# A selective scan over tiles of four states by 32 channels instead of two states by 64

### What does this kernel compute?

```python
for i in range(4):                                   # N_LAYERS
    h = rms(x, norm_w[i])                            # x: 4 x 512 x 256
    xi, z = split(einsum('bld,ed->ble', h, W_in[i])) # 512 channels each
    xc = silu(conv_b[i] + causal_conv4(xi, conv_w[i]))
    delta, Bm, Cm = split(einsum('bld,ed->ble', xc, W_x[i]), [64, 80])
    delta = softplus(einsum('blr,dr->bld', delta, W_dt[i]) + b_dt[i])
    deltaA = exp(delta[..., None] * -exp(A_log[i]))  # 16 states per channel
    BX = (delta * xc)[..., None] * Bm[:, :, None, :]
    hs = scan(h = deltaA * h + BX, over the 512 positions)
    y = einsum('bldn,bln->bld', hs, Cm) + D[i] * xc
    x = x + einsum('bld,ed->ble', y * silu(z), W_out[i])
```

### What was edited?

A wide step scans four states of 32 channels, with four groups of 32 channels side by side: 2048 elements a partition, 16 wide steps an item. The decays are written into a ring of three slots, and the scan and the C product work in place there; before, decays (four slots), states (three) and products (three) had rings of their own. The decay of wide step D waits for the sum of D-3. The copies of delta and delta times x go to four groups of partitions, in 16 transfers of 32 partitions each instead of 4 of 64; C's row takes four transfers of 32 partitions a wide step instead of two of 64 a step. On GpSimd the C product comes first in a wide step. The outputs of the step are drained per 128 channels from two PSUM banks, the output projection is drained in halves, and the step numbers of the other work are moved. Cut to its core:

```diff
-            def c_spread(j, w):
-                W = N_STEP * j + w
-                if W >= 4:
-                    sp.wait_ge(d_hc, W - 3)
-                for s in range(2):
-                    n = 2 * (w % NP) + s
-                    sp.dma_start(m_cb[64 * s:64 * s + 64, w % 4, :],
-                                 d["cs"][j % 2][n:n + 1, :].to_broadcast([64, 512])).then_inc(ld_c[w % 4], 16)
-
-            def both_states(ring, filled, src, c, k):
-                for s in range(2):
-                    for half in range(2):
-                        sp.dma_start(ring[64 * s:64 * s + 64, k, half, :], src[64 * half:64 * half + 64, c, :]).then_inc(filled[k], 16)
+            def c_spread(D):
+                if D >= 2:
+                    sp.wait_ge(d_hc, D - 1)
+                for s in range(4):
+                    n = 4 * (D % NQ) + s
+                    sp.dma_start(m_cb[32 * s:32 * s + 32, D % 2, :],
+                                 d["cs"][D // N_WIDE % 2][n:n + 1, :].to_broadcast([32, 512])).then_inc(ld_c[D % 2], 16)
+
+            def four_states(ring, filled, src, c, k):
+                for g in range(4):
+                    for s in range(4):
+                        sp.dma_start(ring[32 * s:32 * s + 32, k, g, :], src[32 * g:32 * g + 32, c, :]).then_inc(filled[k], 16)
...
+            def weighted(D):
+                pool.wait_ge(d_scan, D + 1)
+                pool.wait_ge(ld_c[D % 2], 64 * (D // 2 + 1))
+                pool.tensor_tensor(m_H[:, D % 3], m_H[:, D % 3], m_cb[:, D % 2:D % 2 + 1, :].to_broadcast([P, 4, 512]),
+                                   ALU.mult).then_inc(d_hc, 1)
...
             def decay(W):
...
+                D, half = W // 2, W % 2
+                i, G, c, q = D // N_WIDE, D // NQ, D % N_WIDE // NQ, D % NQ
+                if half == 0:
+                    if q == 0:
+                        act.wait_ge(fl_dl[G % 2], 256 * (G // 2 + 1))
+                    if D >= 3:
+                        act.wait_ge(d_y, D - 2)
+                    act.activation(m_H[:, D % 3, :, 0:1].rearrange("p g o -> p (g o)"), ones[:, 0:4], ACT.Copy, scale=0.0)
...
+            def add_up(D):
+                c, q = D % N_WIDE // NQ, D % NQ
+                pe.wait_ge(d_hc, D + 1)
+                for g in range(4):
+                    ins = pe.matmul(PS[32 * g:32 * g + 32, c % 2, :], fold, m_H[:, D % 3, g, :],
+                                    start=False, stop=q == NQ - 1)
...
+                v.tensor_tensor(PS[:, 2:6, :], m_dur[:, G % 2],
+                                PS[:, 6:7, :].to_broadcast([P, 4, 512]), ALU.mult).then_inc(d_bx, 1)
...
+                v.tensor_tensor_scan(H, H, PS[:, 2:6, :].rearrange("p g s -> p (g s)"), 0.0,
                                      ALU.mult, ALU.add).then_inc(d_scan, 1)
```

More of the change, by code:

```diff
@@ L111 @@
 N_LAYER, N_BATCH, N_ITEM, N_STATE, N_STEP = 4, 4, 16, 16, 32
-TURNS = ("cv0", "cv1", "cv2", "cv3", "o0", "o1", "o2", "xp", "o3", "dt0", "dt1", "dt2", "dt3",
+N_WIDE = N_STEP // 2
+TURNS = ("cv0", "cv1", "cv2", "cv3", "oa", "xp", "ob", "dt0", "dt1", "dt2", "dt3",
          "z0", "z1", "z2", "z3", "t0", "t1", "xi0", "xi1", "xi2", "xi3")
[L114 to L117, removed]
+O_SLOT = {8: 0, 9: 1, 12: 2, 13: 3}
+O_TAKEN = {10: 0, 14: 1}
+CONV_SLOT = (8, 12, 16, 18)
+CV_SLOT, CV_OUT = (0, 1, 2, 3, 4, 5, 6, 7), (2, 4, 6, 8)
+D_SLOT = {2: 0, 7: 1, 18: 2, 23: 3}
+Y_SLOT, YZ_SLOT = {10: 0, 18: 1, 29: 2}, {11: 0, 19: 1, 31: 2}
 Z_SLOT = (21, 23, 24, 25)
 EARLY = 26
-NP = 8
-FILL_DL, FILL_DU = {8: 2, 16: 3}, {3: 1, 11: 2, 19: 3}
-FIRST_TURNS = ("cv0", "cv1", "cv2", "cv3", "z0", "z1", "z2", "z3", "xp", "dt0", "dt1", "dt2", "dt3",
+NQ = 4
+FILL_DL, FILL_DU = {8: 2, 15: 3}, {2: 1, 10: 2, 17: 3}
+FIRST_TURNS = ("cv0", "cv1", "cv2", "cv3", "z0", "z1", "xp", "z2", "z3", "dt0", "dt1", "dt2", "dt3",
                "t0", "t1", "xi0", "xi1", "xi2", "xi3")
-FIRST_Z, FIRST_T = (9, 10, 11, 12), 20
+FIRST_Z, FIRST_T = (8, 9, 12, 13), 20
 def turns_of(i):
@@ L334, in decoder, with xc_of, xc_half @@
         m_sz = [ar([P, CI, 512]) for k in range(2)]
-        m_xc = ar([P, CI, 512])
+        m_xc = ar([P, 6, 512])
         m_dl = ar([P, CI, 512])
-        m_dlr = ar([P, 2, 2, 512])
         m_du = ar([P, CI, 512])
[L339 to L344, removed]
+        m_dlr = ar([P, 2, 4, 512])
+        m_dur = ar([P, 2, 4, 512])
+        m_H = ar([P, 3, 4, 512])
+        m_cb = ar([P, 2, 512])
         dgd = ar([P, CI, P])
         m_u = [m_u0, wv(13324 + 512, 2, 512)]
-        y_of = lambda i: m_t if i < N_ITEM - 1 else m_dl
+        m_y = m_hn.rearrange("p t n -> p (t n)").rearrange("p (k n) -> p k n", k=2)
+        y_of = lambda i, c: m_y[:, c % 2, :] if i < N_ITEM - 1 else m_dl[:, c, :]
+        def xc_of(j, c):
+            return m_xc[:, (4 * j + c) % 6, :]
+        def xc_half(j, hf):
+            at = (4 * j + 2 * hf) % 6
+            return m_xc[:, at:at + 2, :]
         ar = Arena(7168)
@@ L610, in fill_delta_x @@
                 if G >= 2:
-                    sp.wait_ge(d_bx, NP * (G - 1))
-                both_states(m_dur, fl_du, m_du, c, G % 2)
+                    sp.wait_ge(d_bx, NQ * (G - 1))
+                four_states(m_dur, fl_du, m_du, c, G % 2)
             def e_loads(w):
-                for at, name, to in ((3, "winp", winp), (6, "wval", wval), (7, "wsa", wsa), (9, "wmha", wmha),
-                                     (13, "wlin1", wlin1), (17, "wlin2", wlin2)):
+                for at, name, to in ((9, "winp", winp), (11, "wval", wval), (12, "wsa", wsa), (13, "wmha", wmha),
+                                     (14, "wlin1", wlin1), (19, "wlin2", wlin2)):
                     if at == w:
@@ L626, in _ @@
             c_out(0)
+            sp.wait_ge(ln_mv, LN(3, 2) + 1)
             fill_delta(0, 0)
@@ L637, in _ @@
                         fill_delta_x(i, FILL_DU[w])
-                    if i + 1 < N_ITEM and w == 28:
+                    if i + 1 < N_ITEM and w == 27:
                         fill_delta(i + 1, 0)
+                    if i + 1 < N_ITEM and w == 29:
+                        fill_delta_x(i + 1, 0)
                     if i + 1 < N_ITEM and w == 31:
                         fill_delta(i + 1, 1)
-                        fill_delta_x(i + 1, 0)
                     n = w // 2 if w % 2 else -1
@@ L824, in start_of @@
                     conv_weights(j // B + 1, CONV_SLOT.index(w))
-                if i >= 0 and i % B == B - 1 and w == 18:
-                    pool.wait_ge(d_y, N_STEP * i + 6)
+                if i >= 0 and i % B == B - 1 and w == 29:
+                    pool.wait_ge(d_y, N_WIDE * i + 12)
                     direct_weights(i // B + 1)
-                if w == 15:
+                if w == 13:
                     split(j, 0)
-                if w == 16:
+                if w == 14:
                     split(j, 1)
-                if w in (22, 28):
+                if w in (20, 28):
                     series(j, w // 28)
-                if w in (23, 30):
-                    linear(j, w // 30)
-                if w == 25:
+                if w == 22:
+                    linear(j, 0)
+                if w == 24:
                     delta(j, 0)
-                if w == 27:
+                if w == 26:
                     delta_x(j, 0)
@@ L867, in _ @@
                 for w in range(N_STEP):
-                    weighted(N_STEP * i + w)
+                    if w % 2 == 0:
+                        weighted(N_WIDE * i + w // 2)
                     second_half(i, w)
-                    if i > 0 and w in (4, 6):
-                        gated(i - 1, w // 2 - 2)
+                    if i > 0 and w == 3:
+                        gated(i - 1, 3)
                     if i + 1 < N_ITEM:
                         start_of(i, w)
-            for hf in range(2):
-                gated(N_ITEM - 1, hf)
+                    if w in YZ_SLOT:
+                        gated(i, YZ_SLOT[w])
+            gated(N_ITEM - 1, 3)
             for r in range(B // 2):
@@ L1035, in norm @@
                 act.wait_ge(d_rms, j + 1)
+                if j > 0:
+                    act.wait_ge(sh_ps, turn(j - 3, "t1") + 1)
+                if j > 1:
+                    act.wait_ge(d_yz, CI * (j - 2) + 2)
                 for t in range(T):
@@ L1092, in start_of @@
                     act.sem_inc(sh_ev, 1)
[L1093 removed]
+                if w == 13:
                     act.wait_ge(d_r1, 2 * j + 1)
                     act.activation(m_h2, m_r1, ACT.Copy, scale=from96[:, 0:1]).then_inc(d_r0, 1)
[L1096 removed]
+                if w == 15 and j > 0:
                     act.wait_ge(d_delta, 2 * j)
[L1098 to L1100 removed]
+                if 15 <= w < 19:
+                    c = w - 15
                     src = taken(i, f"dt{c}")
                     if i >= 0:
[L1103 removed]
+                        act.wait_ge(fl_dl[c % 2], 256 * ((CI * i + c) // 2 + 1))
                     bias = mcol[:, l, M_DTB + c:M_DTB + c + 1]
@@ L1137, in silus @@
```

(159 more changed lines are left out.)

99 lines of the change are left out of this document (48 added, 51 removed).

### Where does the old version spend its time?

One profiled execution on the slowest core, in us unless ns is written; L12 is line 12 of the kernel. 1 busy time (PEld: TensorE's weight loads), 2 busy tenths in 40 slices (PEclk: granted clock), 3 DMA queues, 4 the chain that ended last, 5 costly groups with the idle time before them and its releaser, 6 DMA issues.

```text
span 4235.4 us, 51566 instructions
## 1 busy us (share of the span) xinstructions
PE 3663.7 (87%) x16584; PEld 1750.5 (41%) x16584; DVE 3048.9 (72%) x4067; ACT 2325.3 (55%) x4235; POOL 2356.7 (56%) x1238
## 2 busy tenths in 40 slices
PE   7979989889869997788888999888999886798796
PEld 3444444444469995222222222222222221345353
DVE  3575557556641112699999999999999999575757
ACT  3465455545622222767777766676777764162443
POOL 2354345435520003488988898888988887150130
PEclk9999999999989998889999989999989996899898
DMA  6000000000068885344434344444434335000000
GB/s 238 21 6 11 21 16 1 21 16 11 1 266 314 313 312 180 85 111 112 117 106 114 101 123 117 113 111 114 118 110 113 108 105 161 20 11 10 11 1 10
DMA packets 189508, 407.51 MB, mean 96 GB/s; under 512 B 30320, under 2 KB 76272, under 8 KB 183504
## 3 DMA queue, kind: packets, MB, share of 16 engines
q1 hardware_dynamic: 184320, 391.05, 29.6%
q0 software_dynamic: 4944, 13.51, 0.9%
HBM read 304.43 MB, written 32.90 MB: 80 GB/s over the span
## 4 chain that ended last, share of the span: by engine, by line
DVE 37%; PE 24%; issue 17%; POOL 16%; ACT 2%; SPq 2%; DMA 1%; POOLq 0%; another core or an unknown queue 0%; DVEq 0%; ACTq 0%
DVE AR L2149 20%; DVE PS L2141 11%; POOL AR L740 11%; PE PS L1506 6%; POOL AR L853 3%; PE PS L1516 3%; PE PS L1306 3%; PE PS L1314 2%; PE PS L1347 2%; PE PS L1334 2%; SPq L519 1%; PE PS L1369 1%; PE PS L1627 1%; PE PS L1534 1%; PE PS L1566 1%
## 5 line engine op out<-in xcount | busy, mean ns | idle before, releaser
L853 POOL TENSOR_TENSOR AR<-AR 128x1024 f32<-128x1024 f32 x512 | 1213.2, 2382 | 243.5 <-DVE AR L2149 240.5
L2149 DVE TENSOR_TENSOR_SCAN AR<-AR,PS 128x1024 f32<-128x1024 f32 x512 | 1169.9, 2285 | 18.3 <-ACT AR L1161 2.8
L740 POOL TENSOR_TENSOR AR<-AR,rden 128x1024 f32<-128x1024 f32 x320 | 603.1, 1893 | 880.1 <-DVE rden L1856 812.8
L1161 ACT ACTIVATE AR<-AR,mcol 128x511 f32<-128x511 f32 x1024 | 671.7, 711 | 108.7 <-DVE AR L2149 106.5
L2141 DVE TENSOR_TENSOR PS<-AR,PS 128x1024 f32<-128x1024 f32 x512 | 628.6, 1228 | 32.8 <-DMA AR<-AR 11.9
L1627 PE MATMUL PS<-AR,upper 128*64 128x512 f32 x2048 | 633.0, 700 | 3.5 <-POOL AR L853 3.5
L1347 PE MATMUL PS<-ident,AR 128*128 128x128 f32 x2560 | 350.0, 280 | 90.6 <-POOL AR L740 55.6
L1347 PEld LDWEIGHTS PS<-ident,AR 128*128 128x128 f32 x2560 | 276.4, 142 | 318.3 <-POOL AR L740 203.6
L1612 PE MATMUL PS<-AR,sel 64*64 64x512 bf16 x1024 | 225.9, 438 | 191.6 <-DVE PS L2141 189.0
L927 ACT ACTIVATE AR<-PS 128x512 f32<-128x512 f32 x320 | 189.8, 593 | 264.9 <-PE PS L1347 264.0
L1612 PEld LDWEIGHTS PS<-AR,sel 64*64 64x64 bf16 x1024 | 55.9, 106 | 628.1 <-DVE PS L2141 562.8
(11 more groups left out here) (280 smaller groups left out, 4969.5 us busy)
## 6 DMA issues: line engine op xcount, KB each, us to landing
AR<-mid_cs SPq DMA_DIRECT2D x1024, 128.0 KB, 3.0
AR<-in_xw SPq DMA_DIRECT2D x39, 3072.0 KB, 10.4
AR<-AR SPq DMA_DIRECT2D x512, 128.0 KB, 2.9
mid_xs<-AR SPq DMA_DIRECT2D x32, 512.0 KB, 7.7
AR<-mid_xs SPq DMA_DIRECT2D x39, 128.0 KB, 9.6
mid_ys<-AR POOLq DMA_DIRECT2D x39, 128.0 KB, 8.0
AR<-in_ctx SPq DMA_DIRECT2D x8, 512.0 KB, 5.5
AR<-in_mask SPq DMA_DIRECT2D x4, 1024.0 KB, 5.3
```

What stands on the lines that cost most here:

```text
L740: pool.tensor_tensor(probs[:, i % 4], probs[:, i % 4], rden[:, i % 4, :].rearrange("p (q o) -> p q o", o=1).to_broadcast([P, 2, 512]), ALU ...
L853: pool.tensor_tensor(m_HC[:, W % 3], m_H[:, W % 3, :].rearrange("p (c s) -> p c s", c=2), m_cb[:, W % 4:W % 4 + 1, :].to_broadcast([P, 2, ...
L1161: ins = act.activation(m_dA[:, W % 4, half, 1:512], m_dlr[:, G % 2, half, 1:512], ACT.Exp, scale=mcol[:, i // B, at:at + 1])
L2149: v.tensor_tensor_scan(m_H[:, W % 3, :], m_dA[:, W % 4].rearrange("p c s -> p (c s)"), PS[:, 4:6, :].rearrange("p c s -> p (c s)"), 0.0, A ...
```

### What were the times without the change?

| what | before |
| --- | --- |
| time, median of 3 runs (lowest to highest) | 4228.04 us (4225.34 to 4229.85) |
| span of the profiled execution | 4235.4 us |
| start of the first and of the last scan | 1751.1 us, 3618.4 us |
| busy in the stretch 2000 to 3500 us: VectorE | 1472.26 of 1500 us |
| the same: TensorE, GpSimd, ScalarE | 1340.94, 1329.59, 1072.85 us |
| granted TensorE clock in that stretch | 0.92 |
| DMA engines' share in that stretch, rate | 0.41, 112 GB/s |
| whole span: VectorE, GpSimd busy | 3048.9 us, 2356.7 us |

### Faster or slower?

New time over old: 1.1073, so slower.

| what | before | after |
| --- | --- | --- |
| time, median | 4228.94 us (4225.34 to 4232.85, 4 runs) | 4680.54 us (4676.03 to 4685.07, 4 runs) |
| span of the profiled execution | 4235.4 us | 4678.8 us |
| first and last scan | 1751.1, 3618.4 us | 1770.8, 4059.3 us |
| an item, by the scans | 116.9 us | 143.6 us |
| granted TensorE clock in the Mamba stage | 0.92 | 0.77 |

The ratio is 1.1073, with a 95% interval of 1.1057 to 1.1089: 10.7% slower. The stretch from the first scan to the last grew from 1867.3 to 2288.5 us, and the first scan starts 19.7 us later; what follows the last scan takes 617 us before and 620 us after. So the loss lies in the Mamba stage.

A forecast was written before the change was run, and what follows sets the result against it. VectorE sets the pace before; widening alone saves 80 us, giving some 4150 us. SyncE's issues then lose 8 to 10 us an item against 5 gained, 3 to 6 net, 80 us in all: 4305 us, range 4165 to 4430.

The forecast's parts named there:

- the wide instructions save 0.3 us a wide step: VectorE, Mamba stage: half the product and scan instructions save 0.3 us in about 7.1, 5 us an item, 80 in all.
- SyncE issues for 105 to 117 us an item: SyncE's queue: 192 transfers an item instead of 97 take 105 to 117 us; a fill of 16 takes 9 us.
- 100 us of issue stand against 82 us of VectorE's work: Step 27 to step 17 of the next item: eight fills and 12 C spreads outlast VectorE's work, about 100 against 82 us.
- the rings absorb 9 us: C's ring of two slots and the states' ring of three absorb perhaps 9 us, leaving 8 to 10 us lost an item.
- the loss comes by way of C's rows: GpSimd gets C late, then sums, decays and scan run late: 8 to 10 us an item.
- no other loss: Mamba stage: only SyncE's growing transfers were named as a loss, 3 to 6 us an item net of the gain.
- the strongest way to the other side: SyncE: 32-partition transfers issue under 0.5 us or late fills stay within the rings' slack, ending at 4150 us; chance of faster 0.25.

### Why was the prediction wrong?

It named the direction and the main cause, but missed the size by far: 4305 us in 4165 to 4430 us was forecast, 4680.54 us measured.

- Forecast: the wide instructions save 0.3 us a wide step, 80 us in all. Measured: 313 ns, 80 us. The saving is there, but VectorE's work in an item fell by only 2.9 us and not by 5, as its minimum in the computation of delta took 1.6 us longer, twice an item. With 4 transfers in each copy of delta and of delta times x instead of 16 (and so without the replication to the four states), and with GpSimd's second split of B and C put ahead of its C product, the wide kernel ran in 4208.80 us against 4228.16.
- Forecast: SyncE issues for 105 to 117 us an item, 9 us a fill. Measured: SyncE worked 78% of a 143.6 us item, 112 us. This total held; a fill (one such copy) took 10.0 us, and the 1 us more in each of the eight fills is in the stretch of the next point.
- Forecast: between the first fill of an item and the last, 100 us of issue stand against 82 us of VectorE's work (12 wide steps), the rings absorb 9 us, and 8 to 10 us an item are lost; less the 5 us gained, this was put at 3 to 6 us (the difference is 3 to 5). This is the step that failed. In an item followed through the trace, the stretch took 109 us for 11 wide steps; VectorE worked for 79 us of it and was idle for 30, and in the other 34 us of the item it was idle for 0.3. Over the stage VectorE's idle time grew from 2.2 to 31.7 us an item, its work fell by 2.9, and the item grew by 26.7 us. So the rings absorbed nothing visible; the 9 us were guessed from the slots and read from no row. When the first fill began, at 2462.06, GpSimd had just started on the last row of C that it had (2461.95), and it waited 8.81 us for the next.
- Forecast: the loss comes by way of C's rows, which are late on GpSimd and so hold up the sums, the decays and the scan. This is one part of it. Every row of C stands in order behind the fills, and GpSimd waited for it 394 us in 1900, 30 us an item. But the largest of VectorE's waits was for the fills themselves, by its product for the copies of delta times x: 143 us in 1900, once an item, against 82 us of the scan for the decays.
- Forecast: no other loss. There was a second term: GpSimd's second split of B and C, one subtraction for which ScalarE's decays wait, stood on GpSimd behind a C product that itself waited for the scan. In the narrow kernel the product is 2385 ns, in the wide one 4542 ns. With the fills issued as 4 transfers each, moving this one instruction of 1.15 us ahead gave back 142 us; with 16 transfers each it gave back 52 us.

The main cause of the 452 us is the number of transfers that SyncE issues for the copies of delta and delta times x, 16 a fill instead of 4. The two causes make a square: with 16 transfers 4680.54 us, with 16 and the split ahead 4628.62, with 4 transfers 4350.39, with 4 and the split ahead 4208.80 (the runs with 4 move the same bytes, but leave out the replication to the four states). So the transfers cost 330 us with the order as it was made and 420 us with the order mended; the order costs 52 us behind the full queue and 142 us behind a light one. The kernel before, given 16 transfers a fill and nothing else, took 4601.54 us, 373 us more. What the forecast named as the strongest way to the other side, issues under 0.5 us or enough slack in the rings, did not come: an issue of a fill took 10.0 / 16 = 0.63 us. Whether issuing part of the fills from another engine's queue gives the loss back was not tried.

### What carries over to other kernels?

When a tile is cut into more groups of partitions, count the transfers, not the bytes: multiply them by the issue time of the queue in the trace, and compare each burst with the work that runs beside it. Where the burst is longer, take the full difference as lost unless a row shows slack, and ask what small, urgent transfer stands behind the burst in the same queue. When an instruction on an in-order engine is doubled in length, look at what stands behind it: a short one that others wait for belongs ahead.

### What did the hardware show that was not expected?

- The time that a copy within SBUF holds SyncE's queue did not depend on its size in these runs. For 16 partitions of 2 KB (the kernel before with 16 transfers a fill) a fill of 16 took 10.02 us, for 32 partitions 10.01 us, and for 128 partitions four took 2.42 us: 0.63, 0.63 and 0.61 us each, for 32, 64 and 256 KB.
- VectorE's minimum in the computation of delta (the cap, a TENSOR_SCALAR of 128x1024, SBUF to SBUF) took 667 ns or up to six times that (3987 ns in the kernel after). In the run with 4 transfers a fill and GpSimd's order as it was, the timeline (start us, us, engine) shows it beside GpSimd's C product:

```profile
2572.43 4.52 POOL L865 TENSOR_TENSOR AR<-AR 128x2048 f32<-128x2048 f32 x1 [6.49 <-DVE AR L2177]
...
2573.52 3.98 DVE L2158 TENSOR_SCALAR AR<-AR 128x1024 f32<-128x1024 f32 x1 [1.17 <-ACT AR L1138]
```

The product started first and ended at 2576.95; the cap ended at 2577.50, 0.55 us later, about as if it had started only then. Its mean went from 693 ns before to 2275 ns after, 1.6 us x 32, some 50 us of VectorE's time. With 4 transfers a fill and the split ahead it was 817 ns: there the cap started first, at 2508.64 against 2508.80 for the product, and took 0.67 us. With 16 transfers and the split ahead it stayed at 2454 ns. The Trainium skill, page "SBUF — State Buffer", section "SBUF: two separate sides", says that VectorE and GpSimd share a pair of ports as an exclusive lock, which whoever starts first keeps to the end of its instruction, and that VectorE needs it in a two-port mode or, against a GpSimd instruction that reads SBUF, with two SBUF inputs. The trace agrees: the cap, behind a product that had started first, was held 3.98 us, while the scan, which has one input in PSUM, had 4407 to 4422 ns throughout. That the cap runs in such a mode is not shown by a run.
- The granted TensorE clock fell from 0.92 to 0.77 of full speed in the stage as TensorE's busy share fell from 1341 us of 1500 to 1246 us of 1900, and the matmuls of the sum became longer, 683 to 795 ns (their weights are 32 columns wide, before 64). With 4 transfers a fill and the split ahead it was 0.84, and that kernel took 4208.80 us. That the lower clock cost time of its own was not isolated.
